# Attention turns of an audio tower: order of ScalarE's exponential, copies and norms, and of VectorE's gate comparison

### What does this kernel compute?

```python
h = _L0_tok_ref(x, kernel)                      # conv, tanh, sigmoid, scan
h = h + _L0_attn_ref(_layernorm(h))             # softmax(n n^T) n * n, within a sequence
h = h + _L0_ffn_ref(_layernorm(h), ...)
h = h + _L1_attn_ref(_layernorm(h), W, b)       # below
h = h + _L1_ffn_ref(_layernorm(h), ...)         # 8 experts, one per token

def _L1_attn_ref(emb, W, b):                    # emb: 8 x 748 x 128
    ft = einsum('lbe,oe->lbo', emb, W) + b
    q, k, v = split(ft.reshape(L, B * 8, 48).transpose(1, 0, 2), 3)
    scores = einsum('bld,bmd->blm', q, k) * 16 ** -0.5   # l, m: the 8 sequences
    mask = scores == 0                                   # masked scores drop out
    attn = softmax(where(mask, -inf, scores)); attn = where(mask, 0, attn)
    return einsum('blm,bmd->bld', attn, v)...

def _L1_ffn_ref(x, Wg, bg, W1, b1, W2, b2):
    probs = softmax(xf @ Wg + bg)
    pmax, routes = max(probs), argmax(probs)
    xs = xf * pmax[:, None]
    ...                                         # relu(xs W1[e] + b1[e]) W2[e] + b2[e]
    return out_tok[argsort(routes)]
```

### What does the change do?

On ScalarE, `head_exp` moves ahead of `keep_keys_values` in all turns, and ahead of `h2_of` too from turn 2 to turn 3; the norm of the first turn, `n2_of(1, 0)`, moves behind the attention step (2, 0); the norm `n2_of(i + 1, 1)` moves ahead of a `pv` copy; and `gate_exp` moves behind the second group of key copies. On VectorE, `route` and `route_weight` of turns 2 to 4 move down, to either side of the first `pool_values`. The work itself stays as it was.

```diff
@@ ScalarE @@
-                            if (j, l) == (i + 1, SEQS - 1):
+                            if (j, l) == ((i + 1, SEQS - 1) if i > 0 else (i + 2, 0)):
                                 n2_of(i + 1, 0)
                             if (j, l) == (i + 2, 0):
                                 copy_t("q", i + 1, 0)
                             if i >= 2 and j == i + 2 and l in (0, 1):
                                 n3_of(i - 2, i - 2, GROUP_L[l], l == 1)
                             if (j, l) == (i + 2, 1):
-                                h2_of(i + 1, 0)
+                                if i < 2:
+                                    h2_of(i + 1, 0)
+                                head_exp(i)
+                                if i >= 2:
+                                    h2_of(i + 1, 0)
                                 keep_keys_values(i + 1, 0)
-                                head_exp(i)
                             if i >= 2 and j == i + 2 and l in (2, 3):
                                 copy_t("g", i - 2, l - 2)
+                        if i < last - 1:
+                            n2_of(i + 1, 1)
                         copy_pv(*turn[-1])
                         if i == last - 1:
                             copy_t("q", i + 1, 0)
                             n3_of(i - 2, i - 2, ALL_L)
                             h2_of(i + 1, 0)
+                            head_exp(i)
                             keep_keys_values(i + 1, 0)
                             copy_t("g", i - 2, 0)
                             copy_t("g", i - 2, 1)
-                            head_exp(i)
-                        n2_of(i + 1, 1)
+                        if i == last - 1:
+                            n2_of(i + 1, 1)
                         copy_t("q", i + 1, 1)
+                        keep_keys_values(i + 1, 1)
                         if i >= 2:
                             gate_exp(*parts3(i - 2)[0])
-                        keep_keys_values(i + 1, 1)
@@ VectorE @@
                         softmax_out(i)
+                        gated = i - 1 if i == last else i - 2
                         own_values(i, 1)
-                        if i >= 2:
-                            gated = i - 1 if i == last else i - 2
+                        if i == last:
                             route(gated, *parts3(gated)[0])
                         own_values(i, 0)
-                        if i >= 2:
+                        if i == last:
                             route_weight(gated, *parts3(gated)[0])
                         third_residual(i)
                         if i == last:
                             moments_h3(i, *parts3(i)[0])
                         if i + 2 < POS:
                             sums(i + 2, 0)
+                        if 2 <= i < last:
+                            route(gated, *parts3(gated)[0])
                         pool_values(i, 0)
+                        if 2 <= i < last:
+                            route_weight(gated, *parts3(gated)[0])
                         pool_values(i, 1)
```

### What did one profiled run look like?

The page is one execution under the profiler, slowest core; times in us unless marked ns, Lnnn a source line. Parts: engine busy times, 40 slices in busy tenths (PEclk is TensorE's granted clock), DMA queues, the critical chain, the costliest instruction groups (busy, mean ns, idle before and its releaser), DMA issues. The chain is left out here.

```text
span 576.4 us, 10437 instructions
## 1 busy us (share of the span) xinstructions
PE 431.8 (75%) x3106; PEld 400.3 (69%) x3106; DVE 427.6 (74%) x895; ACT 311.7 (54%) x758; POOL 334.1 (58%) x353
## 2 busy tenths in 40 slices
PE   4979999899967877799599565430422299999995
PEld 4979989897966876798588552320302199999995
DVE  6678767462848989978978989989569955556554
ACT  2446576656746565587487474361310176676651
POOL 3645743132859899887896897716209677740000
PEclk9979999999989978979979976555565599999999
DMA  4000250000000100100200200200371256765553
GB/s 149 28 27 28 75 163 1 2 1 1 1 1 1 37 2 1 37 1 2 73 1 1 73 2 0 73 0 0 105 206 43 85 156 191 211 203 163 163 167 91
DMA packets 37316, 36.96 MB, mean 64 GB/s; under 512 B 7228, under 2 KB 26844, under 8 KB 37132
## 3 DMA queue, kind: packets, MB, share of 16 engines
q1 hardware_dynamic: 35612, 32.82, 19.5%
q0 software_dynamic: 1504, 3.08, 2.1%
q10 hardware_dynamic: 144, 0.38, 0.2%
HBM read 27.00 MB, written 9.27 MB: 63 GB/s over the span
## 5 line engine op out<-in xcount | busy, mean ns | idle before, releaser
L1189 PE MATMUL scores_ps<-nT_all 128*128 128x128 f32 x576 | 77.2, 288 | 1.9 <-ACT expo L593 1.6
L1198 PE MATMUL pv_ps<-n_aug,expo 128*128 128x129 f32 x576 | 76.1, 283 | 1.9 <-ACT pv_sb L602 1.8
L1189 PEld LDWEIGHTS scores_ps<-nT_all 128*128 128x128 f32 x576 | 73.8, 204 | 4.0 <-ACT expo L593 1.8
L1198 PEld LDWEIGHTS pv_ps<-n_aug,expo 128*128 128x128 f32 x576 | 71.9, 200 | 2.9 <-issue 2.3
L469 POOL TENSOR_TENSOR pool_products<-queries_keys 128x1024 f32<-128x1024 f32 x24 | 56.2, 2366 | 12.8 <-ACT values L661 8.1
L1521 PE MATMUL y_ps<-w_now,hidden_T 128*128 128x128 f32 x432 | 59.5, 281 | 2.7 <-DVE y_bias L1713 2.3
L479 POOL TENSOR_TENSOR pool_products<-pool_probs,values 128x1024 f32<-128x1024 f32 x24 | 55.5, 2345 | 9.7 <-DVE pool_probs L973 9.7
L1511 PE MATMUL hT_ps<-xT_sorted,w_now 128*128 x432 | 58.6, 280 | 0.0
L1476 POOL DMA_INDIRECT h_all<-expert_rows,source x47 | 47.8, 1018 | 17.3 <-DMA h_all<-expert_rows,source 7.8
L593 ACT ACTIVATE expo<-scores_ps,shift_col 128x384 f32<-128x384 f32 x96 | 52.7, 575 | 8.2 <-PE scores_ps L1189 5.9
L1521 PEld LDWEIGHTS y_ps<-w_now,hidden_T 128*128 128x128 f32 x432 | 52.4, 191 | 6.1 <-issue 4.5
(11 more groups left out here) (225 smaller groups left out, 1092.2 us busy)
## 6 DMA issues: line engine op xcount, KB each, us to landing
w_now<-w SPq DMA_DIRECT2D x54, 256.0 KB, 3.3
expert_rows<-h_all SPq DMA_DIRECT2D x6, 512.0 KB, 4.6
out<-y SPq DMA_DIRECT2D x46, 64.0 KB
x_in<-xT SPq DMA_DIRECT2D x7, 375.0 KB, 3.0
h_rows<-h SPq DMA_DIRECT2D x5, 512.0 KB, 3.3
w_sb<-w SPq DMA_DIRECT2D x1, 2048.0 KB, 8.4
h_all<-expert_rows,source POOLq DMA_INDIRECT x47, 3.7
tokw_sb<-tok_w SPq DMA_DIRECT2D x3, 192.0 KB, 4.2
```

The lines of the kernel that those rows point to most:

```text
L1189: last = pe.matmul(bank[:, m * P:(m + 1) * P], nT_all[:, l, at:at + P], nT_all[:, l, j * P:(j + 1) * P], start=True, stop=True)
L1198: last = pe.matmul(pv_ps[:, 0:D + 1], expo[l % 2][:, m, :], n_aug[:, l, m, :], start=(m == 0), stop=(m == POS - 1))
```

### How long did it take before?

| | |
|---|---|
| median of 3 runs | 576.91 us (574.13 to 577.52) |
| the profiled execution | 578.12 us, span 576.4 us |
| mean granted TensorE clock | 0.863 |
| TensorE busy (matmul) | 431.8 us, 75% |
| VectorE busy | 427.6 us, 74% |
| ScalarE busy | 311.7 us, 54% |
| GpSimd busy | 334.1 us, 58% |

### What was expected?

The prediction took VectorE to bound the kernel between about 170 and 390 us. It summed 8.7 + 2.2 = 10.9 us of gain, took off 0.4 us for new small waits, and forecast 566.4 us, range 562 to 573 us.

### Did it help?

The kernel now needs 1.6% less time.

The changed kernel takes 568.1 us, the median of four runs (566.08 to 568.18), against 577.21 us before (574.13 to 577.79, four runs): 9.1 us less. The ratio is 0.9841, with a 95% interval of 0.9804 to 0.9877. The profiled execution took 568.11 us, with a span of 566.4 us. The forecast was 566.4 us, in a range of 562 to 573.

A forecast was written before the change was run, and what follows sets the result against it.

The forecast's parts named there:

- That idle time leaving VectorE's queue leaves the span: Between about 170 and 390 us other engines wait on VectorE more than it on them, so its idle time should leave the span.
- The exponential, 8.7 us over five blocks: Head exponential on ScalarE, run first, ends VectorE's waits: 1.3 + 1.3 + 2.2 + 2.4 + 1.5 = 8.7 us; a sixth, about 2.5 us, stays.
- The gate comparison, 2.2 us: Moving the comparison down VectorE's queue lets the gate matmul finish first, removing 2.2 us of waits in two pieces.
- new small waits: Allowance of 0.4 us taken off the forecast's summed gain of 10.9 us.
- Moving the norms is worth little.: On ScalarE, the norm moves gain little, because its copies for the next block are already early.
- GpSimd's wait for `rec`: GpSimd's 10.0 us of waiting shortens but is off the path, since GpSimd then waits for later VectorE statistics.
- The other side, 584 us: ScalarE stands at the exponential; work behind slips some 2 us in five blocks, about 584 us; slower by over 1%: 0.04.

### Why the prediction came out nearly right, and where its steps missed

The forecast was 10.5 us less (566.4 us); the kernel became 9.1 us faster (568.1 us). The number is good in part by luck: the price for the two main moves was too high, and the norms, priced at nearly nothing, made up for much of it.

**The main cause.** In the turns, VectorE's queue sets the pace, and two things held it: the head exponential, which ScalarE wrote behind norms and key copies, and right behind it the gate matmul. The time fell because the change takes VectorE off both at once. Moving the exponential alone gave nothing (576.18 us against 575.96): its waits fell from 12.6 to 3.6 us and the waits for the gate matmul rose from 2.2 to 8.4 us. VectorE then came to the gate comparison 8.1 us after the scores, and the gate matmul ended 12.2 us after them. Moving the gate comparison alone gave nothing (575.17 us). With both moved and the norms left, the kernel took 570.07 us, 5.6 to 5.9 us less than before: VectorE comes to the comparison 13.6 to 13.9 us after the scores and waits there no more. In the changed kernel's turns 2 and 3 the matmul ended 12.2 us after the scores, and the comparison started 13.7 us after them. The rest of the gain came with the norms, below. `gate_exp` moved together with the comparison in every one of these kernels, so its own share isn't known. The Trainium skill, Perfetto Trace Analysis, section Optimization Strategy, advises to find the gaps on the limiting engine and make what blocks it start sooner or end faster. The traces agree, with a second step to it: after the first gap closed, the gap behind it opened from 1.09 to 4.21 us.

**That idle time leaving VectorE's queue leaves the span.** Right for the whole change: the turns became 9.1 us shorter in the trace (8.4 us against a second trace of the kernel before), and the median fell by 9.1 us. Wrong for the exponential alone: there 9.0 us of its waits went, and the time stayed.

**The exponential, 8.7 us over five blocks.** The mechanism was right in the fourth block: VectorE now goes on 0 us after its statistics, where it had waited 2.39 us. But as a price it holds only beside the routing. The forecast added 8.7 and 2.2 us as if each stood by itself; the two moves, made together without the norms, gave 5.6 to 5.9 us and not 10.9. In the whole change, intervals from one block's softmax to the next that hold only the exponential became 1.55 and 1.74 us shorter (forecast 1.3 and 2.2); those with a gate wait too, 3.40 and 2.59 us (forecast 3.5 and 2.6). That the last two fit so well is partly chance, as against the second trace of the kernel before they became 1.78 and 3.40 us shorter.

**The gate comparison, 2.2 us.** This term was mis-sized. Both waits of 1.09 us went, but the routing weight of block 2 now comes later in VectorE's queue, behind a residual of 0.7 us and a reduction of 2.3 us, and on it hang ScalarE's expert rows, block 3's norm, two transposes with their copies, and block 3's gate matmul. For that matmul VectorE waits 1.79 us in the last turn, so the term is 0.4 us. ScalarE's timeline in the changed kernel shows the chain:

```profile
349.33 2.45 ACT L673 ACTIVATE h_all<-n,pmax 128x128 f32<-128x128 f32 x8 [2.46 <-DVE pmax L1051]
351.89 3.19 ACT L613 ACTIVATE n<-h,shift_n,rstd_h 128x128 f32<-128x128 f32 x8
356.28 0.60 ACT L608 ACTIVATE n_work_T<-t_ps 128x512 f32<-128x512 f32 x1 [1.21 <-PE t_ps L1222]
358.15 0.60 ACT L608 ACTIVATE n_work_T<-t_ps 128x512 f32<-128x512 f32 x1 [1.27 <-PE t_ps L1222]
```

VectorE's timeline shows both ends of it; its own work was done at 360.79 us:

```profile
349.09 0.20 DVE L1051 RECIPROCAL pmax<-max_logit 128x8 f32<-128x8 f32 x1
...
358.50 2.29 DVE L938 TENSOR_REDUCE head_scores<-own_products 128x128 f32<-128x2048 f32 x1
362.58 0.22 DVE L1033 TENSOR_REDUCE max_logit<-gate_ps 128x8 f32<-128x64 f32 x1 [1.79 <-PE gate_ps L1270]
```

The same two ends in the kernel before:

```profile
358.30 0.20 DVE L1045 RECIPROCAL pmax<-max_logit 128x8 f32<-128x8 f32 x1
...
372.96 0.22 DVE L1027 TENSOR_REDUCE max_logit<-gate_ps 128x8 f32<-128x64 f32 x1
```

From the weight to the end of the gate matmul it takes 13.2 us in both (349.29 to 362.48, and 358.50 to 371.68). VectorE came to the comparison 14.5 us behind the weight before, and 11.5 us behind it now: 3.0 us less, where there were 1.3 us to spare.

With the routing of that one turn put back, the wait was gone and the interval fell from 44.21 to 42.46 us. The term was 1.79 us too high, and the forecast had taken off 0.4 us for new small waits; the difference, 1.4 us, is the shortfall of the whole, but only because the other errors offset each other, as the last paragraph of this section shows.

**"Moving the norms is worth little."** Too low, as far as the runs tell: with both norm moves undone the kernel took 570.07 us instead of 568.1, 2.0 us more, or 3.5 us by the ratios to the kernel before (0.9902 and 0.9841), whose intervals just meet. The turns took 264.70 us instead of 262.89, though the undone kernel's trace had the higher granted clock in turn 0 (1.00 of full speed against 0.83 from 168 to 174 us). Part of the gain is a tie to the routing: `gate_exp` now closes ScalarE's turn, and without the norm ahead of the `pv` copy VectorE's weight waited 2.1 us for it. The first turn's norm mostly moves a wait: VectorE's wait for the `pv` copy fell from 7.95 to 2.49 us, and its wait for the exponential in that turn rose from 2.40 to 5.25, with 0.99 us in between; in two traces with the same clock there the turn is 0.4 us shorter with the norm moved (27.07 against 27.44 us). With that norm left moved and the other put back the time was 568.66 us; the split between the two stays open.

**GpSimd's wait for `rec`, called off the path.** Right: it fell from 10.0 to 1.4 us, and it fell to 1.7 us too when the gate comparison alone moved and the time stayed (575.17 us).

**The other side, 584 us, by ScalarE standing at the exponential while all behind it slips by 2 us a block.** (Five times 2 us would be 587 us; the prediction doesn't say why it took less.) ScalarE did stand at the exponential, 1.3 us in the fourth block and 5.0 us in all, but with the exponential ahead of the key copies, these start 2.06 us after the scores are ready (290.62 to 292.68), where it was 1.45 us before (297.64 to 299.09). So they slip by 0.6 us, not by 2, and the next blocks' keys still come in time: no wait of VectorE for them appears in the turns. The gate matmul slips with them, from 11.6 to 12.2 us after the scores, which costs nothing where VectorE comes to it after 13.7 us.

**Errors that offset each other.** The two moves without the norms gave 5.6 to 5.9 us. Less the 0.4 us of the routing, that leaves 5.2 to 5.5 us for the exponential, over 3 us under the forecast's 8.7. (By the traces, 272.00 to 264.70 us, it would be 6.9 us, but the first of them is of an execution 2 us above its kernel's median.) The norms, which the forecast left out, brought 2.0 to 3.5 us. By the ratios the two errors are equally large, 3.5 us each.

### What carries over to other kernels?

A wait that an engine in strict order shows is the part of a release time that sticks out behind the last one; when the first of two waits in a row is removed, work out when the releaser of the second arrives by its own chain, and price them together. Here the gate matmul ended 11.5 us after the scores before, and 12.2 us after them with the exponential moved up; VectorE, coming to it 8.1 us after them, waited 4.2 us, and coming 13.7 us after them, not at all. When a step moves down a busy queue to spare a wait, follow also what it releases, into the next turn: a weight that came 3.0 us nearer to the next turn's comparison, with 1.3 us to spare, cost 1.79 us there.

### What did the runs show of the hardware?

One trace's clock can be worth as much as one of these terms. In turn 0 the changed kernel and the one with turn 4 routed early run the same instructions, yet their intervals are 28.42 and 27.07 us. The changed kernel's busy time by window (length, then busy us of PE, PEld, DVE, ACT and POOL with instruction counts, granted clock, DMA share, GB/s):

```profile
156.00:162.00 6.00, 3.70 (x34) 3.51 (x32) 3.51 (x3) 2.02 (x5) 5.33 (x9) 1.00 0.01 3
162.00:168.00 6.00, 3.57 (x17) 3.58 (x18) 4.44 (x13) 2.82 (x6) 4.22 (x7) 0.60 0.00 0
168.00:174.00 6.00, 6.00 (x39) 5.46 (x39) 1.11 (x2) 3.79 (x10) 3.72 (x10) 0.83 0.00 0
```

The same windows of the kernel with turn 4 routed early:

```profile
156.00:162.00 6.00, 3.86 (x35) 3.67 (x33) 3.52 (x3) 2.17 (x5) 5.35 (x9) 1.00 0.01 3
162.00:168.00 6.00, 3.43 (x19) 3.43 (x20) 4.60 (x13) 2.88 (x7) 4.27 (x8) 0.72 0.00 0
168.00:174.00 6.00, 6.00 (x49) 5.46 (x48) 2.23 (x5) 4.94 (x12) 4.05 (x12) 1.00 0.00 0
```

In both, TensorE had been idle for 4.7 us before its transposes at about 164.5 us. Its clock then averaged 0.60 and 0.83 of full speed in the one trace, a mix of the 1.2 and the 2.4 GHz level, and 0.72 and 1.00 in the other, so it came back to 2.4 GHz later in the first. A group of 12 `pv` matmuls took 2.54 us there and 1.50 us here, and the exponential behind them came at 172.25 and 171.06 us. The Trainium skill, TensorE: Matmul & The Clock Gate, section What's actually happening, says that a gate sets the array's clock by how busy it has recently been; the trace agrees: in these windows the clock is below 1.00 only after the idle stretch.
